# A two-layer graph attention kernel: denominators of heads 0 to 3 from key tiles added on GpSimd, normalising and the b_v bias on ScalarE, weights held twice

## What was changed

GpSimd adds the two key tiles of `pT` for heads 0 to 3 (`add_tiles`), and the denominators of these heads take one matmul each on the sum in place of two. GpSimd weighs heads 0, 2 and 4, VectorE the other five. ScalarE normalises layer 0 and adds b_v, both of which GpSimd did; b_fc is added on VectorE with the residual. `pT` is held twice (`wait_pT_free`), the tiles of layer 0 from the masked scores to the normalised weights are one tile `att0`, in place, and x_in has four buffers (`X_BUFFERS = 4`). In the setup the rows w_q and w_k are spread over the partitions by a matmul with ones, and the dot products with b_fc are matmuls too. The order of all five engines is new, in the setup, the loop and the end. The core of the diff, in the order buffers, SyncE, GpSimd, ScalarE, VectorE, TensorE:

```diff
-POOL_HEADS = (0, 2, 4, 6)
+POOL_HEADS = (0, 2, 4)
...
-        ones = sb("ones", [P, HD])
+        ones = sb("ones", [P, P])
...
-        row0 = sb("row0", [P, 3, FEAT])
+        row0 = sb("row0", [1, 2 * FEAT])
...
-        x_in = pair("x_in", [P, FT, NODES])
+        x_in = [sb(f"x_in{i}", [P, FT, NODES]) for i in range(X_BUFFERS)]
...
-        masked = pair("masked", [P, NT, NODES])
+        att0 = pair("att0", [P, NT, NODES])
         top0, top0q, shift0 = pair("top0", [P, NT]), pair("top0q", [P, NT]), pair("shift0", [P, NT])
-        leaky = pair("leaky", [P, NT, NODES])
-        p0 = pair("p0", [P, NT, NODES])
         sum0, rec0 = pair("sum0", [P, NT]), pair("rec0", [P, NT])
-        p0n = pair("p0n", [P, NT, NODES])
...
-        pT = sb("pT", [P, HEADS, NT, NODES])
-        lnD, recD = pair("lnD", [P, GROUPS, NODES]), pair("recD", [P, GROUPS, NODES])
+        pT = pair("pT", [P, HEADS, NT, NODES])
+        sums = sb("sums", [P, 4, NODES])
+        recD = pair("recD", [P, GROUPS, NODES])
...
+        def wait_pT_free(engine, k, h):
+            if k >= 2 and h < 4:
+                engine.wait_ge(summed_sb, count(k - 2, 2, 2))
+                engine.wait_ge(av_ps, count(k - 2, GROUPS, 1))
+            elif k >= 2:
+                engine.wait_ge(d_ps, count(k - 2, GROUPS, 2))
+                engine.wait_ge(av_ps, count(k - 2, GROUPS, 2))
...
+            load_w0()
             load_x(0)
-            load_w0()
             load_adj(0)
             load_x(1)
             load_weights1()
+            load_adjT(0)
+            load_x(2)
+            load_adjT(1)
...
-            def add_bfc(k):
-                pool.wait_ge(x_loaded[k % 2], dma_count(k))
-                if k == 0:
-                    pool.wait_ge(s_cols, 16)
-                if k >= 2:
-                    pool.wait_ge(x1T_sb, count(k - 1))
-                for c in range(FT):
-                    op = nc.gpsimd.tensor_scalar(xb[k % 2][:, c, :], x_in[k % 2][:, c, :], bfc_col[:, c:c + 1], 1.0, ALU.add, ALU.mult)
-                op.then_inc(xb_sb, 1)
...
-            def normalize(k):
-                pool.wait_ge(rec0_sb, count(k + 1))
-                if k >= 2:
-                    pool.wait_ge(pT_ps, count(k - 1))
-                for t in range(NT):
-                    op = nc.gpsimd.tensor_scalar(p0n[k % 2][:, t, :], p0[k % 2][:, t, :], rec0[k % 2][:, t:t + 1], 1.0, ALU.mult, ALU.mult)
-                op.then_inc(p0n_sb, 1)
...
-                nc.gpsimd.tensor_tensor(pT[:, h, :, :], pT[:, h, :, :], wT[k % 2][:, :, :], ALU.mult).then_inc(pooled_sb, 1)
+                nc.gpsimd.tensor_tensor(pT[k % 2][:, h, :, :], pT[k % 2][:, h, :, :], wT[k % 2][:, :, :], ALU.mult).then_inc(pooled_sb, 1)
+            def add_tiles(k, n):
+                wait_weighted(pool, k, 2 * n + 1)
+                if k >= 1:
+                    pool.wait_ge(d_ps, count(k - 1, GROUPS, 1))
+                h = slice(2 * n, 2 * n + 2)
+                nc.gpsimd.tensor_tensor(sums[:, h, :], pT[k % 2][:, h, 0, :], pT[k % 2][:, h, 1, :], ALU.add).then_inc(summed_sb, 1)
...
             def step(k):
-                normalize(k - 2)
-                penalize(k - 1)
-                add_bfc(k - 1)
-                add_eps(k - 5)
-                if has(k - 6):
-                    add_x1(k - 6)
-                add_bv(k - 4)
                 weigh(k - 5, 0)
+                split_c(k - 3)
                 weigh(k - 5, 2)
-                split_c(k - 3)
+                add_tiles(k - 5, 0)
+                x1_low(k - 2)
+                add_tiles(k - 5, 1)
                 weigh(k - 5, 4)
-                x1_low(k - 2)
-                weigh(k - 5, 6)
                 shift(k - 4)
                 x_low(k)
+                penalize(k)
+                add_eps(k - 3)
+                add_x1(k - 5)
...
-            act.dma_start(row0[:, 0:2, :], rows0[0:2, :].partition_broadcast(P)).then_inc(s_rows, 16)
-            act.dma_start(row0[:, 2:3, :], rows0[2:3, :].partition_broadcast(P)).then_inc(s_rows, 16)
+            act.dma_start(row0[:, :], rows0).then_inc(s_rows, 16)
...
+            def normalize(k):
+                act.wait_ge(rec0_sb, count(k + 1))
+                for t in range(NT):
+                    op = nc.scalar.activation(att0[k % 2][:, t, :], att0[k % 2][:, t, :], ACT.Copy, scale=rec0[k % 2][:, t:t + 1])
+                op.then_inc(p0n_sb, 1)
...
+            def add_bv(k):
+                act.wait_ge(x1T_sb, count(k + 1))
+                if k == 0:
+                    act.wait_ge(s_cols, 16)
+                if k >= 2:
+                    act.wait_ge(yout_sb, count(k - 1))
+                for c in range(FT):
+                    op = nc.scalar.activation(x1b[k % 2][:, c, :], x1T[k % 2][:, c, :], ACT.Identity, bias=bv_col[:, c:c + 1])
+                op.then_inc(x1b_sb, 1)
...
                 if h in pool_heads(k):
-                    dst = pT[:, h, :, :]
-                    if k >= 1:
-                        act.wait_ge(d_ps, count(k - 1, GROUPS, h // 4 + 1))
-                        act.wait_ge(av_ps, count(k - 1, GROUPS, h // 4 + 1))
+                    dst = pT[k % 2][:, h, :, :]
+                    wait_pT_free(act, k, h)
...
             def step(k):
-                shift_0(k - 2)
-                exp0(k - 2)
-                q_high(k - 3)
-                copy_shift(k - 5)
-                k_high(k - 3)
-                if has(k - 6):
-                    log_d(k - 6)
-                if has(k - 6):
-                    reciprocal_d(k - 6)
-                p0T_high(k - 2)
-                exp(k - 5, 0)
-                exp(k - 5, 1)
-                copy_v(k - 3)
                 exp(k - 5, 2)
                 exp(k - 5, 3)
-                x_high(k)
+                x1_high(k - 2)
+                fp_high(k - 1)
                 exp(k - 5, 4)
                 exp(k - 5, 5)
-                x1_high(k - 2)
-                fp_high(k - 1)
                 copy_c(k - 3)
                 exp(k - 5, 6)
                 exp(k - 5, 7)
+                x_high(k)
                 leak(k - 1)
+                shift_0(k - 1)
+                k_high(k - 2)
+                exp0(k - 1)
+                copy_shift(k - 4)
+                q_high(k - 2)
+                normalize(k - 1)
+                log_d(k - 5)
+                reciprocal_d(k - 5)
+                p0T_high(k - 1)
+                exp(k - 4, 0)
+                exp(k - 4, 1)
+                copy_v(k - 2)
+                add_bv(k - 3)
...
+                        nc.vector.tensor_tensor_reduce(products[:, FT * n + t, :], w0[:, t, 0:FEAT], S[:, FEAT * n:FEAT * n + FEAT], 1.0, 0.0,
+                                                       ALU.mult, ALU.add, w0[:, t, FEAT + n:FEAT + n + 1]).then_inc(s_u, 1)
...
-                nc.vector.tensor_tensor(x1T[k % 2][:, :, :], halves(x_bank(k)), xb[k % 2][:, :, :], ALU.add).then_inc(x1T_sb, 1)
+                for c in range(FT):
+                    op = nc.vector.scalar_tensor_tensor(x1T[k % 2][:, c, :], halves(x_bank(k))[:, c, :], bfc_col[:, c:c + 1],
+                                                        x_in[k % X_BUFFERS][:, c, :], ALU.add, ALU.add)
+                op.then_inc(x1T_sb, 1)
...
-                if k >= 1:
-                    dve.wait_ge(d_ps, count(k - 1, GROUPS, h // 4 + 1))
-                    dve.wait_ge(av_ps, count(k - 1, GROUPS, h // 4 + 1))
-                nc.vector.tensor_tensor(pT[:, h, :, :], halves(t_bank(k, h)), wT[k % 2][:, :, :], ALU.mult).then_inc(vectored_sb, 1)
+                wait_pT_free(dve, k, h)
...
+                pe.wait_ge(s_ones, 1)
+                pe.wait_ge(s_rows, 16)
+                pe.matmul(S[:, :], ones[0:1, :], row0[:, :], start=True, stop=True).then_inc(s_wrow, 1)
+                pe.wait_ge(s_cols, 16)
+                for t in range(FT):
+                    op = pe.matmul(D[:, 0:2], bfc_col[:, t:t + 1].to_broadcast([P, P]), wqk_col[:, t, :], start=(t == 0), stop=(t == FT - 1))
+                op.then_inc(s_dots, 1)
...
-                if j == 0:
-                    wait_weighted(pe, k, 4 * g + 3)
-                    if g == 0 and k >= 1:
+                if g == 0:
+                    pe.wait_ge(summed_sb, count(k, 2, 2))
+                    if k >= 1:
                         pe.wait_ge(lnD_sb, count(k))
-                    elif g == 0:
+                    else:
                         pe.wait_ge(x1T_sb, count(3))
+                elif j == 0:
+                    wait_weighted(pe, k, 7)
                 for r in range(4):
-                    op = pe.matmul(halves(D)[HD * r:HD * r + HD, g, :], ones[:, :], pT[:, 4 * g + r, j, :],
-                                   start=(j == 0), stop=(j == NT - 1), tile_position=(0, HD * r))
-                if j == NT - 1:
+                    op = pe.matmul(halves(D)[HD * r:HD * r + HD, g, :], ones[:, 0:HD], sums[:, r, :] if g == 0 else pT[k % 2][:, 4 + r, j, :],
```

(241 more changed lines are left out.)

696 lines of the change are left out of this document (305 added, 391 removed).

## What the kernel has to compute

```python
def layer0(feats, adj_mat, W_fc, b_fc, w_q, b_q, w_k, b_k):      # one head
    feat_proj = einsum('bnd,de->bne', feats, W_fc) + b_fc
    q = feat_proj @ w_q + b_q
    k = feat_proj @ w_k + b_k
    masked = q + swapaxes(k, 2, 1) + (1.0 - adj_mat) * -1e9
    masked = where(masked >= 0, masked, 0.01 * masked)
    return einsum('bnm,bmd->bnd', softmax(masked, -1), feat_proj) + feats

def layer1(x, adjacency, W_q, b_q, W_k, b_k, W_v, b_v, w_g, b_g):  # 8 heads of 32
    Q, K, V = [(x @ W + b).reshape(B, N, 8, 32) for W, b in ((W_q, b_q), (W_k, b_k), (W_v, b_v))]
    scores = einsum('bihd,bjhd->bhij', Q, K) / sqrt(32)
    a, c = x @ w_g[:256], x @ w_g[256:]
    scores = scores + (a[:, :, None] + c[:, None, :] + b_g + log(adjacency + 1e-9))[:, None]
    return einsum('bhij,bjhd->bihd', softmax(scores, -1), V).reshape(B, N, 256) + x

out = layer1(layer0(x, adj, ...), adj, ...)        # x, adj: 32 x 256 x 256, float32
```

## Where the time went without the edit

| | before |
|---|---|
| time, median of 3 runs (lowest, highest) | 573.93 us (571.81, 574.74) |
| the profiled execution: time, span in the trace | 575.52 us, 573.7 us |
| mean granted TensorE clock | 0.988 of full |
| TensorE matmuls busy | 536.4 us, 93% |
| VectorE busy | 435.2 us, 76% |
| ScalarE busy | 403.6 us, 70% |
| GpSimd busy | 453.3 us, 79% |
| all waits of TensorE that the trace names, largest | 12.3 us, for the low part of W_fc, once |

### Profiler output for the unedited kernel

One profiled execution on the slowest core, in us unless ns is written; L12 is line 12 of the kernel. 1 busy time (PEld: TensorE's weight loads), 2 busy tenths in 40 slices (PEclk: granted clock), 3 DMA queues, 4 the chain that ended last, 5 costly groups with the idle time before them and its releaser, 6 DMA issues. The chain is left out here.

```text
span 573.7 us, 15737 instructions
## 1 busy us (share of the span) xinstructions
PE 536.4 (93%) x5312; PEld 448.8 (78%) x5312; DVE 435.2 (76%) x919; ACT 403.6 (70%) x904; POOL 453.3 (79%) x677
## 2 busy tenths in 40 slices
PE   1678999999999999999999999999999999999996
PEld 1567888888888888888888888878888887886653
DVE  6436878778788888788788877887787878777564
ACT  2554777777777787777877777777777776766544
POOL 7155798888888898888888988888889878875555
PEclk9799999999999999999999999999999999999989
DMA  5236566676666766776766766756667665654731
GB/s 181 67 88 159 142 165 159 167 181 147 169 167 168 169 163 155 178 177 149 170 163 167 171 142 171 182 135 171 167 162 171 160 163 122 165 135 109 179 72 64
DMA packets 68287, 87.42 MB, mean 152 GB/s; under 512 B 8560, under 2 KB 43504, under 8 KB 68208
## 3 DMA queue, kind: packets, MB, share of 16 engines
q1 hardware_dynamic: 67776, 86.02, 61.3%
q10 hardware_dynamic: 432, 0.40, 0.3%
HBM read 26.62 MB, written 8.39 MB: 61 GB/s over the span
## 5 line engine op out<-in xcount | busy, mean ns | idle before, releaser
L1077 DVE TENSOR_REDUCE top<-S 128x2 f32<-128x512 f32 x248 | 171.5, 692 | 54.4 <-PE S L1452 48.0
L468 POOL TENSOR_TENSOR pT<-pT,wT 128x512 f32<-128x512 f32 x126 | 161.8, 1294 | 12.6 <-ACT pT L729 9.7
L1452 PE MATMUL S<-stacks 98*128 98x256 f32 x496 | 110.0, 304 | 3.4 <-DMA stacks<-c_rows 1.3
L729 ACT ACTIVATE pT<-T 128x512 f32<-128x512 f32 x126 | 74.9, 595 | 36.9 <-PE T L1502 36.1
L729 ACT ACTIVATE T<-T 128x512 f32<-128x512 f32 x124 | 72.8, 587 | 35.9 <-PE T L1502 35.8
L1502 PE MATMUL T<-stacks 100*128 100x256 f32 x500 | 93.9, 290 | 2.4 <-DMA stacks<-shift_rows 2.1
L1452 PEld LDWEIGHTS S<-stacks 98*128 98x128 f32 x496 | 76.3, 191 | 20.9 <-issue 14.3
L1085 DVE TENSOR_TENSOR pT<-T,wT 128x512 f32<-128x512 f32 x124 | 85.2, 687 | 8.4 <-ACT T L729 5.1
L1502 PEld LDWEIGHTS T<-stacks 100*128 100x128 f32 x500 | 72.5, 190 | 6.2 <-DMA stacks<-shift_rows 3.3
L1516 PE MATMUL OD<-pT,ones 128*32 128x256 f32 x1024 | 69.4, 387 | 0.7 <-DVE pT L1085 0.7
L1532 PE MATMUL OD<-pT,V 128*32 128x256 f32 x1024 | 69.3, 386 | 0.0
(11 more groups left out here) (155 smaller groups left out, 1497.0 us busy)
## 6 DMA issues: line engine op xcount, KB each, us to landing
stacks<-parts SPq DMA_DIRECT2D x384, 128.0 KB, 2.4
x_in<-in_x SPq DMA_DIRECT2D x32, 256.0 KB, 3.4
adj_nat<-in_adj SPq DMA_DIRECT2D x32, 256.0 KB, 3.0
adj_tr<-in_adj_T SPq DMA_DIRECT2D x32, 256.0 KB, 3.0
out<-y_out SPq DMA_DIRECT2D x32, 256.0 KB, 2.8
stacks<-c_rows SPq DMA_DIRECT2D x32, 16.0 KB
stacks<-shift_rows SPq DMA_DIRECT2D x32, 16.0 KB
row<-in_rows ACTq DMA_DIRECT2D x1, 256.0 KB, 4.4
```

What stands on the lines that cost most here:

```text
L468: nc.gpsimd.tensor_tensor(pT[:, h, :, :], pT[:, h, :, :], wT[k % 2][:, :, :], ALU.mult).then_inc(pooled_sb, 1)
L729: nc.scalar.activation(dst, halves(t_bank(k, h)), ACT.Exp).then_inc(e_sb, 1)
L1077: nc.vector.tensor_reduce(top1[k % 2][:, :, column:column + 1], halves(s_bank(k, h)), AX.X, ALU.max).then_inc(top1_sb, 1)
L1452: op = pe.matmul(halves(s_bank(k, h))[:, t, :], stacks[k % 2][0:SHIFT_ROW, 0, r, g, P * t:P * t + P], stacks[k % 2][0:SHIFT_ROW, 1, r, g, ...
```

## Timing with the edit

The edit cost 1.1% of the run time.

| | before | after |
|---|---|---|
| time, median of 4 runs each (lowest, highest) | 574.34 us (571.81, 575.08) | 580.67 us (579.91, 582.26) |
| ratio, 95% interval | | 1.0109 [1.0076, 1.0143] |
| the profiled execution: time, span | 575.52 us, 573.7 us | 579.91 us, 578.1 us |
| mean granted TensorE clock | 0.988 | 0.981 |
| TensorE, VectorE busy | 536.4, 435.2 us | 536.0, 470.7 us |

What follows compares the result with a forecast made beforehand. The prediction took TensorE to bound the kernel where the change acts, busy for 200.00 of 200 us. From 573.9 us it took 14 for removed matmuls and 4 at the start, giving 556 us, range 546 to 569.

Steps and rivals of the forecast that it cites:

- the sum: Whole kernel: 573.9 us less 14 for removed matmuls and less 4 at the start, giving 556 us.
- The loop: Elements up to the shift row of element 24: 10.6 us less, as 24 x 0.44.
- the end: From the shift row of element 24 on: 3.5 us less, as 8 x 0.44, with no term of its own.
- the start: Setup: W_fc loaded first, rows spread by matmul, element 0 ahead of element 1; 4 us less.
- the rest moves work between engines that have room: Per element: ScalarE gains about 1.9 us to 14.4, VectorE rises to 14.1, GpSimd becomes lighter.
- the removed matmuls: Denominators of group 0 on TensorE: 8 of 32 instructions go, 0.44 us per element, 14 us over 32.
- The prediction's period near 15.8 us: One element after the change takes near 15.8 us, where it took 16.23 from 300.01 to 316.24 us.
- The rival that was named: ScalarE, in order at 14.4 us, keeps 2.4 us of waits per element: period 16.8, about 588 us; slower: chance 0.09.

## Afterwards

### Why the prediction was wrong

**The main cause of the slower kernel.** The kernel took 580.67 us where it had taken 574.34, against 556 forecast. It lost time in the loop because the new order of VectorE lets a tiny pass collide with a GpSimd pass on the path that opens each element's denominators. `add_q`, an addition of two columns with both operands in SBUF, now runs while GpSimd weighs head 4. It then takes 0.9 us in place of 0.15, up to the moment at which GpSimd ends. Behind it wait the row maximum of head 7, GpSimd's four small shift passes, and TensorE's shift row, the two matmuls that open the denominators. TensorE waited there 10.9 us in 23 elements, where the loop of the kernel before had no such wait. Two runs take the collision away from either side. With `add_q` moved behind the row maximum, the ratio to the kernel before fell from 1.0109 to 0.9991 [0.9956, 1.0025] (575.62 us). With VectorE untouched and GpSimd's weighting moved behind the shift, it fell to 1.0036 [1.0012, 1.0060] (576.10 us). In both `add_q` took 0.15 or 0.16 us in the loop and the wait was gone. The kernel before, with `add_q` put at the new place, kept its time (ratio 0.998), since GpSimd was idle at that moment: the place isn't the cause, the overlap is.

**How much of the miss it is.** The collision explains why the kernel got slower, and not why the gain is missing. By the three parts of the profiled executions, the sum had 18.1 us less and 4.4 us more came. The loop missed by 14.8 us and the end by 10.4, and the start was 2.7 better. Without the collision the loop was shorter by 5.9 us in the one run and 4.5 in the other, 30 to 40% of what it missed. The other 9 to 10 us of the loop and most of the end are taken up below; no run gives them back.

**Wrong, the step that failed: "the rest moves work between engines that have room".** The sums of busy time were close (14.4 us of VectorE and 13.8 of ScalarE per element measured, 14.1 and 14.4 forecast). What they can't show is the order within an element. VectorE is in order, and the row maximum of head 7 opens a chain of four GpSimd passes that TensorE awaits. A delay of 0.75 us at that point costs an undisturbed element 0.58 us (16.36 us with the collision, 15.78 without), with VectorE idle for 12% of the loop. The diff put `add_q` between the mask and that maximum, and GpSimd's weighting next to it; the prediction read neither as a dependence.

**Right in kind, too large in sum: the removed matmuls.** The prediction had 8 denominator instructions of an element worth 0.44 us on TensorE's path, 14 us in 32 elements. With these matmuls put back into the changed kernel, the period of undisturbed elements rose from 16.36 to 16.80 us, and the kernel took 588.18 us, ratio 1.0202 [1.014, 1.0264]. So an undisturbed element has the term at its size. But the loop grew by 8.2 us and not by 10.6, the profiled span by 9.9, and the ratio by 0.0093, about 5 us. The 14 us were nowhere to be had, as other waits take a part.

**Wrong in size: what is left when TensorE has slack.** The prediction's period near 15.8 us exists: without the collision, undisturbed elements took 15.78 us. But the mean was 16.20 us, hardly below the 16.27 before, so of the 10.6 us that the sum had in the loop 1.7 were left. In that trace TensorE waits for the transfers that fill the stacks. SyncE issues row c and then the stack transfers one after another at 0.6 us each, and one that TensorE awaited landed 3.99 us after its issue. This reading is not isolated by a run. What speaks for a limit other than TensorE's own work is that four kernels have nearly one mean, 16.20 to 16.27 us, while their undisturbed elements take 15.78 to 16.23 us: the kernel before, the same with `add_q` moved, and the two without the collision.

**Left out: the end.** The written-out end was counted as 8 elements at 0.44 us less, 3.5 us, and became 6.9 us longer. TensorE's waits there grew by 6.2 us, from 5.1 to 11.3. Its granted clock is at the lower level, 1.2 GHz, from about 546 to 567 us (before: 543 to 550). The length doesn't need that: with `add_q` moved in the loop and the end left alone, the lower level lasted 6.8 us as in the kernel before, and the end still took 132.7 us. With four moves in the end's order the part shrank from 133.3 to 131.4 us (576.06 us in all, ratio 1.0035 [1.0017, 1.0054]), and its waits to 10.0; with the store of element 27 moved alone it stayed at 133.1. What would remove the rest of these waits is open.

**Right in sign: the start.** It was put at 4 us less and gave 6.7.

**The rival that was named is not the cause.** The prediction's way to a slower kernel was ScalarE, in order and too full, with a period of 16.8 us. ScalarE is busy for 13.8 us of a 16.45 us mean period, no large wait of TensorE in the loop ends at it, and the period fell to 15.78 us in clean elements with ScalarE's work unchanged.

### What to carry to other kernels

When a change reorders an engine that isn't the bottleneck, follow the chain of single passes that ends in the bottleneck's next instruction, and look at what the other engines run at that moment: a sum of busy time per element says only that a period is possible. A tiny pass whose mean in the trace is several times its usual length is worth a look at the timeline of all engines, since its extra time can be another engine's. Work taken off the busiest engine gives its full time only in elements that wait for nothing else, so look for the next wait before multiplying by the number of elements. And count a written-out start or end as stretches of their own, not as so many elements of the loop.

### What the runs showed of the hardware

A VectorE addition of 128x2 with both operands in SBUF lasted as long as what was left of a GpSimd pass over 128x512: it started at 310.25 us, GpSimd's pass at 309.83 lasted 1.31 us, so 0.89 us were left, and the addition took 0.91 us. In 23 of the loop's 24 elements the addition took 0.90 to 0.93 us and ended 14 to 22 ns behind GpSimd's pass; in the other it started 0.87 us into that pass and took 0.45 us. It happened also once in the kernel before:

```profile
475.99 2.54 POOL L468 TENSOR_TENSOR pT<-pT,wT 128x512 f32<-128x512 f32 x2
...
476.32 0.97 DVE L1029 TENSOR_TENSOR top0q<-top,qk 128x2 f32<-128x2 f32 x1
```

Passes of VectorE with an operand in PSUM kept their length under the same GpSimd pass: the mask 0.42 us, the row maximum 0.69, both in the timelines above. So did a reciprocal with its single operand in SBUF (0.15 us at 313.66, under a GpSimd pass from 312.91 to 314.19).

The Trainium skill, page "SBUF — State Buffer", section "SBUF: two separate sides", says that VectorE and GpSimd share a pair of ports as an exclusive lock: a VectorE pass with two SBUF inputs and a GpSimd pass that reads SBUF exclude each other for the whole instruction, and whichever starts first holds them. By that rule `add_q` should wait for GpSimd's end and the other passes not at all; the trace agrees, 0.91 us against 0.89 left.

The blocked time is inside the instruction's own length and counts as busy, so VectorE's busy time rose with it (14.4 us per element of the loop, and 13.8 with `add_q` moved behind the row maximum), and no wait of VectorE in the trace names GpSimd.
